# Four banks for half 1's expert sums, relu on ScalarE, and a numerator on VectorE in a two-layer fused kernel

## What was changed

Half 1's nine expert sums rotate through four banks: `outs[1]`, `outs[0]`, and the two ring banks that the hidden tiles no longer use at that time. In `first_bank` and half 0's sums nothing changes. ScalarE makes relu of k and of q from PSUM into SBUF, behind the exponential of each; VectorE's separate cut goes away, and one instruction makes min(exp, 1) + relu from SBUF. Half 0's numerator is made by VectorE behind its scans of k v, half 1's stays on GpSimd. On GpSimd half 1's bias sum stands ahead of half 0's second power, instead of behind half 0's numerator. The order of TensorE's instructions stays as it was.

```diff
+        late_outs = [outs[1], outs[0], ring[0], ring[1]]
+        out_bank = [[outs[o % 2] for o in range(OUTS)], [late_outs[o % 4] for o in range(OUTS)]]
...
 def wait_ring(what, i):
                     if ring[n] is attn_bank[0]:
                         pe.wait_ge(x3_ready[0].sem, x3_ready[0].nth())
+                    else:
+                        last = max(o for o in range(OUTS) if out_bank[1][o] is ring[n])
+                        pe.wait_ge(combined[1].sem, combined[1].nth(last))
...
 def second(h, t):
-                elif j == 0 and n in (OUTS, OUTS + 1):
-                    wait_hidden(HALVES * NT - 1, outs[n % 2])
+                elif j == 0 and h == 1 and o < 4:
+                    wait_hidden(HALVES * NT - 1, out_bank[1][o])
                 elif j == 0:
-                    hb, ob = divmod(n - 2, OUTS)
-                    pe.wait_ge(combined[hb].sem, combined[hb].nth(ob))
+                    pe.wait_ge(combined[h].sem, combined[h].nth(o - (4 if h else 2)))
...
-                last = pe.matmul(outs[n % 2][:, 0:L], ...
+                last = pe.matmul(out_bank[h][o][:, 0:L], ...
...
+            def relus(h, z, which, dst, done):
+                act.wait_ge(z[h].sem, z[h].nth())
+                act.activation(pair(dst[h]), qkv_bank[h][which][:, 0:D], ACT.Relu).then_inc(done[h].sem, 1)
...
-            exps(0, k_z, 1, k_low, k_exp)
-            exps(0, q_z, 0, q_low, q_exp)
+            exps(0, k_z, 1, k_exp_t, k_exp)
+            relus(0, k_z, 1, k_relu_t, k_relu)
+            exps(0, q_z, 0, q_exp_t, q_exp)
+            relus(0, q_z, 0, q_relu_t, q_relu)
...
             def combine(h, o):
-                bk = outs[(h * OUTS + o) % 2][:, 0:L]
+                bk = out_bank[h][o][:, 0:L]
...
-            def cut(h, low, exp, done):
-                dve.wait_ge(exp[h].sem, exp[h].nth())
-                dve.tensor_scalar(pair(low[h]), pair(low[h]), 1.0, None, ALU.min).then_inc(done[h].sem, 1)
-
-            def elu1(h, bk, low, phi, cut_done, done):
-                dve.wait_ge(cut_done[h].sem, cut_done[h].nth())
-                dve.scalar_tensor_tensor(out=pair(phi[h]), in0=bk[:, 0:D], scalar=0.0, in1=pair(low[h]), op0=ALU.max, op1=ALU.add).then_inc(done[h].sem, 1)
+            def elu1(h, low, low_done, high, high_done, phi, done):
+                dve.wait_ge(low_done[h].sem, low_done[h].nth())
+                dve.wait_ge(high_done[h].sem, high_done[h].nth())
+                dve.scalar_tensor_tensor(out=pair(phi[h]), in0=pair(low[h]), scalar=1.0, in1=pair(high[h]), op0=ALU.min, op1=ALU.add).then_inc(done[h].sem, 1)
...
+            def numerator(h):
+                dve.wait_ge(q_ready[h].sem, q_ready[h].nth())
+                dve.wait_ge(kv_scanned[h].sem, kv_scanned[h].nth(2 * CT - 1))
+                dve.tensor_tensor(pair(num[h]), pair(q_phi[h]), pair(kv_state[h]), ALU.mult).then_inc(num_ready[h].sem, 1)
...
             keys(0)
-            cut(0, q_low, q_exp, q_min)
             key_sums(0)
             queries(0)
             combine(1, 0)
             combine(1, 1)
             inverses(0)
             values(0)
+            numerator(0)
             combine(1, 2)
             attend(0)
...
             key_sums(1)
-            cut(1, q_low, q_exp, q_min)
             queries(1)
...
             rstd(0, 1)
+            x1_plus_bias(1)
             rstd(1, 0)
-            numerator(0)
-            x1_plus_bias(1)
             rstd(2, 0)
```

More of the change, by code:

```diff
@@ L146, in program @@
         mix, mix_t = halves("mixture", [P, L]), halves("mixture_turned", [P, P])
-        k_low, k_phi, kv, q_low, q_phi, k_state, kv_state, qk, num, inv, o_t = (
-            halves(n, [P, CT, P]) for n in ("k_low", "k_phi", "kv", "q_low", "q_phi", "k_state", "kv_state", "q_k", "numerator", "inverse_wide", "attn_turned"))
+        k_exp_t, k_relu_t, k_phi, kv, q_exp_t, q_relu_t, q_phi, k_state, kv_state, qk, num, inv, o_t = (
+            halves(n, [P, CT, P]) for n in ("k_exp", "k_relu", "k_phi", "kv", "q_exp", "q_relu", "q_phi", "k_state", "kv_state", "q_k", "numerator", "inverse_wide", "attn_turned"))
         rden = halves("inverse_denominators", [P, HEADS])
@@ L214, in program @@
             S2(n) for n in ("mix_turn", "mix_copied", "up_z", "y2_ready", "x2_ready", "x2_turn", "x2_copied"))
-        k_z, v_z, q_z, k_exp, q_exp, k_min, q_min, k_ready, q_ready, kv_ready, kv_scanned = (
-            S2(n) for n in ("k_z", "v_z", "q_z", "k_exp", "q_exp", "k_min", "q_min", "k_ready", "q_ready", "kv_ready", "kv_scanned"))
+        k_z, v_z, q_z, k_exp, q_exp, k_relu, q_relu, k_ready, q_ready, kv_ready, kv_scanned = (
+            S2(n) for n in ("k_z", "v_z", "q_z", "k_exp_done", "q_exp_done", "k_relu_done", "q_relu_done", "k_ready", "q_ready", "kv_ready", "kv_scanned"))
         qk_ready, num_ready, den_z, den_max, den_inv, inv_wide, inv_turn, o_ready, attn_z, x3_ready, x3_turn, x3_copied = (
@@ L408, in second @@
                     pe.wait_ge(idle_done.sem, idle_done.nth())
-                elif j == 0 and n in (OUTS, OUTS + 1):
-                    wait_hidden(HALVES * NT - 1, outs[n % 2])
+                elif j == 0 and h == 1 and o < 4:
+                    wait_hidden(HALVES * NT - 1, out_bank[1][o])
                 elif j == 0:
-                    hb, ob = divmod(n - 2, OUTS)
-                    pe.wait_ge(combined[hb].sem, combined[hb].nth(ob))
+                    pe.wait_ge(combined[h].sem, combined[h].nth(o - (4 if h else 2)))
                 if e < 0:
                     pe.wait_ge(sw2_ready.sem, sw2_ready.nth())
-                    pe.matmul(outs[n % 2][:, 0:L], hid[h][:, t, :], sw2_tenth[:], start=True, stop=False)
+                    pe.matmul(out_bank[h][o][:, 0:L], hid[h][:, t, :], sw2_tenth[:], start=True, stop=False)
                     pe.wait_ge(gate_copied[h].sem, gate_copied[h].nth())
                     pe.wait_ge(idle_done.sem, idle_done.nth())
-                    pe.matmul(outs[n % 2][:, 0:L], rest_t[h][:], idle_rows[:], start=False, stop=True).then_inc(out_z[h].sem, 1)
+                    pe.matmul(out_bank[h][o][:, 0:L], rest_t[h][:], idle_rows[:], start=False, stop=True).then_inc(out_z[h].sem, 1)
                     return
-                last = pe.matmul(outs[n % 2][:, 0:L], hid[h][:, t, :], w[:, EW2[e] + j * P:EW2[e] + (j + 1) * P],
+                last = pe.matmul(out_bank[h][o][:, 0:L], hid[h][:, t, :], w[:, EW2[e] + j * P:EW2[e] + (j + 1) * P],
                                  start=j == 0, stop=j == HID[e] // P - 1)
@@ L833, in _ @@
                 ffn(0, i)
-            exps(1, k_z, 1, k_low, k_exp)
-            exps(1, q_z, 0, q_low, q_exp)
+            exps(1, k_z, 1, k_exp_t, k_exp)
+            relus(1, k_z, 1, k_relu_t, k_relu)
+            exps(1, q_z, 0, q_exp_t, q_exp)
+            relus(1, q_z, 0, q_relu_t, q_relu)
             ffn(0, 4)
@@ L979, in combine @@
                 ins.then_inc(combined[h].sem, 1)
-            def cut(h, low, exp, done):
-                dve.wait_ge(exp[h].sem, exp[h].nth())
-                dve.tensor_scalar(pair(low[h]), pair(low[h]), 1.0, None, ALU.min).then_inc(done[h].sem, 1)
-            def elu1(h, bk, low, phi, cut_done, done):
-                dve.wait_ge(cut_done[h].sem, cut_done[h].nth())
-                dve.scalar_tensor_tensor(out=pair(phi[h]), in0=bk[:, 0:D], scalar=0.0, in1=pair(low[h]), op0=ALU.max, op1=ALU.add).then_inc(done[h].sem, 1)
+            def elu1(h, low, low_done, high, high_done, phi, done):
+                dve.wait_ge(low_done[h].sem, low_done[h].nth())
+                dve.wait_ge(high_done[h].sem, high_done[h].nth())
+                dve.scalar_tensor_tensor(out=pair(phi[h]), in0=pair(low[h]), scalar=1.0, in1=pair(high[h]), op0=ALU.min, op1=ALU.add).then_inc(done[h].sem, 1)
             def keys(h):
-                cut(h, k_low, k_exp, k_min)
-                elu1(h, qkv_bank[h][1], k_low, k_phi, k_min, k_ready)
+                elu1(h, k_exp_t, k_exp, k_relu_t, k_relu, k_phi, k_ready)
             def key_sums(h):
@@ L1013, in queries @@
             def queries(h):
-                elu1(h, qkv_bank[h][0], q_low, q_phi, q_min, q_ready)
+                elu1(h, q_exp_t, q_exp, q_relu_t, q_relu, q_phi, q_ready)
                 dve.wait_ge(q_ready[h].sem, q_ready[h].nth())
```

## The program it belongs to

```python
x = layernorm(x + gated_recurrence(x))
x = layernorm(x + experts(x))          # 8 experts, top 2, hidden 128..512, all experts computed
x = layernorm(x + linear_attention(x))
x = layernorm(x + hadamard_ffn(x))

# linear_attention
q, k, v = split(x @ w_qkv)             # 16 heads of 16
q, k = elu(q) + 1, elu(k) + 1          # = min(exp(z), 1) + max(z, 0)
running_kv   = decay_scan(k * v)
running_ksum = decay_scan(k)
den = clip(sum(q * running_ksum, head), 1e-6)
out = (q * running_kv / den) @ w_out
```

## Where the time went without the edit

| what | value |
|---|---|
| time, median of 3 runs | 88.26 us (88.23 to 88.44) |
| the profiled execution | 88.21 us, span of its slowest core 86.3 us |
| spans of all cores | 85.2 to 86.3 us, granted clock 0.98 to 1.00 |
| TensorE matmul busy | 78.8 us (91%) |
| VectorE busy | 58.5 us (68%) |
| ScalarE busy | 39.7 us (46%) |
| GpSimd busy | 9.1 us (11%) |
| chain that ended last | PE 69%, ACT 12%, DVE 11% |
| cut of q to 1, half 0 (VectorE, at 44.01 us) | 0.28 us |
| a table load of ScalarE (at 41.63 us) | 1.28 us |
| half 1's bias sum on GpSimd (at 48.87 us) | 0.73 us |

### Profiler output for the unedited kernel

One profiled execution on the slowest core, in us unless ns is written; L12 is line 12 of the kernel. 1 busy time (PEld: TensorE's weight loads), 2 busy tenths in 40 slices (PEclk: granted clock), 3 DMA queues, 4 the chain that ended last, 5 costly groups with the idle time before them and its releaser, 6 DMA issues.

```text
span 86.3 us, 1657 instructions; the slowest of 8 cores (85.2 to 86.3 us)
## 1 busy us (share of the span) xinstructions
PE 78.8 (91%) x586; PEld 68.9 (80%) x586; DVE 58.5 (68%) x205; ACT 39.7 (46%) x112; POOL 9.1 (11%) x24
## 2 busy tenths in 40 slices
PE   5999989999989999999999798899999999999910
PEld 3799925566789999998996695799998969999910
DVE  0184679998998686866888678266996652629570
ACT  4405996999139664889921010215223022212810
POOL 6000002302100200002000602020003020002000
PEclk9999999999999999999999999999999999999996
DMA  0999999999999840000000000000000000000012
GB/s 3 233 170 250 280 292 314 326 335 334 322 342 319 296 175 8 0 0 0 0 0 0 0 8 0 0 4 0 0 8 0 0 0 0 0 0 0 0 61 61
DMA packets 2617, 8.93 MB, mean 103 GB/s; under 512 B 425, under 2 KB 818, under 8 KB 2226
## 3 DMA queue, kind: packets, MB, share of 16 engines
q1 hardware_dynamic: 2322, 8.38, 32.2%
q10 hardware_dynamic: 288, 0.46, 1.8%
HBM read 8.57 MB, written 0.26 MB: 102 GB/s over the span
## 4 chain that ended last, share of the span: by engine, by line
PE 69%; ACT 12%; DVE 11%; issue 3%; POOL 1%; DVEq 0%
PE bank L500 16%; PE bank L422 10%; PE bank L397 8%; PE bank L294 7%; PE bank L523 4%; PE bank L463 3%; ACT L709 3%; PE bank L517 2%; PE bank L440 2%; PE bank L487 2%; PE bank L308 2%; PE bank L287 2%; PE bank L335 2%; ACT L756 1%; ACT L689 1%
## 5 line engine op out<-in xcount | busy, mean ns | idle before, releaser
L737 ACT ACTIVATE expert_hidden<-bank,vectors_sb 128x128 f32<-128x128 f32 x42 | 13.2, 375 | 5.8 <-PE bank L397 5.4
L500 PE MATMUL bank<-x_turned,weights_sb 128*128 128x128 f32 x128 | 15.6, 275 | 0.0
L500 PEld LDWEIGHTS bank<-x_turned,weights_sb 128*128 128x128 f32 x128 | 15.2, 192 | 0.2
L422 PE MATMUL bank<-weights_sb,expert_hidden 128*128 128x128 f32 x80 | 12.8, 281 | 0.8 <-DVE mixture L977 0.5
L397 PE MATMUL bank<-gelu_h,weights_sb 128*128 128x128 f32 x84 | 13.0, 279 | 0.2 <-ACT gelu_h L728 0.2
L422 PEld LDWEIGHTS bank<-weights_sb,expert_hidden 128*128 128x128 f32 x80 | 10.6, 191 | 1.7 <-issue 1.6
L397 PEld LDWEIGHTS bank<-gelu_h,weights_sb 128*128 128x128 f32 x84 | 11.2, 191 | 0.7 <-ACT gelu_h L728 0.4
L765 ACT ACTIVATE expert_hidden<-bank 128x128 f32<-128x128 f32 x16 | 4.3, 278 | 14.6 <-PE bank L500 14.4
L294 PE MATMUL bank<-warm 128*128 128x128 f32 (+1 forms) x34 | 9.2, 430 | 0.9 <-DVE warm L1114 0.9
L294 PEld LDWEIGHTS bank<-warm 128*128 128x128 f32 x34 | 6.5, 264 | 2.9 <-issue 2.0
L1033 DVE SCALAR_TENSOR_TENSOR expert_hidden<-expert_hidden,bank 128x128 f32<-128x128 f32 x16 | 4.5, 279 | 5.6 <-ACT expert_hidden L765 5.6
(11 more groups left out here) (155 smaller groups left out, 118.4 us busy)
## 6 DMA issues: line engine op xcount, KB each, us to landing
weights_sb<-in_weights SPq DMA_DIRECT2D x3, 1024.0 KB, 21.4
weights_sb<-in_weights SPq DMA_DIRECT2D x4, 512.0 KB, 10.4
weights_sb<-in_weights SPq DMA_DIRECT2D x2, 768.0 KB, 14.5
weights_sb<-in_start SPq DMA_DIRECT2D x1, 400.0 KB, 7.1
weights_sb<-in_start ACTq DMA_DIRECT2D x1, 384.0 KB, 4.5
weights_sb<-in_weights SPq DMA_DIRECT2D x1, 384.0 KB, 16.7
weights_sb<-in_weights SPq DMA_DIRECT2D x1, 264.0 KB, 11.0
weights_sb<-in_start SPq DMA_DIRECT2D x1, 256.0 KB, 5.0
```

The source lines that it names most:

```text
L422: last = pe.matmul(outs[n % 2][:, 0:L], hid[h][:, t, :], w[:, EW2[e] + j * P:EW2[e] + (j + 1) * P], start=j == 0, stop=j == HID[e] // P - 1)
L500: last = pe.matmul(in_ring(h, j)[:, g * P:(g + 1) * P], w[:, col:col + P], x3_t[h][:, kt, :], start=kt == 0, stop=kt == CT - 1)
L737: act.activation(hid[h][:, t, :], first_bank[h * NT + t][:, 0:P], ACT.Gelu, bias=b).then_inc(hid_ready[h].sem, 1)
```

## A guess before measuring

Between 42 and 55 us TensorE's short stops were taken to set the end; 0.5 us at the output product, with hand-overs and slightly earlier denominators, made 0.6 to 0.7 us, kept to the end: 87.65 us, range 87.30 to 88.10.

## Timing with the edit

Run time went down by 0.65%.

The changed kernel takes 87.50 us (median of 21 runs, 87.04 to 88.52), the kernel before 88.06 us in the same comparison (21 runs, 87.77 to 88.92). The ratio is 0.9935, 95% interval 0.9917 to 0.9952: by the ratio 0.57 us less, by the medians 0.56. The ratios leave out two slow runs, one of 88.52 us of the changed kernel and one of 97.17 us with relu alone. The spans of the cores are 84.7 to 85.6 us (85.2 to 86.3 before), the granted clock 0.99 to 1.00 (0.98 to 1.00 before).

What follows compares the result with a forecast made beforehand.

Steps and rivals of the forecast that it cites:

- The stop at the fifth sum goes: Half 1's expert sums: with four banks the 0.52 us stop between third and fifth sum was to vanish.
- The output product comes 0.5 us earlier, bound by VectorE and TensorE alike at 49.3 us: Half 0's attention output product: start near 49.3 instead of 49.82, VectorE at about 49.3 and TensorE at 49.30; 0.5 us.
- Two hand-overs of 0.11 us, before the fourth and the eighth sum, go as well: Half 1's expert sums: two further hand-overs of 0.11 us were to vanish.
- Relu delays k by 0.08 us, and the missing cut leaves VectorE ahead: Ahead of the scans: relu delays k by 0.08 us; q's cut saves 0.28, some 0.2 on the chain.
- The bias sum on GpSimd moves into idle time: GpSimd: the bias sum was to move into idle time; no size was given.
- Half 1's cheaper elu brings nothing, as TensorE has no gap to give behind 55 us: Half 1, behind 55 us: no gain from the cheaper elu, TensorE being busy 10.00 of 10.00 us.
- Slower ends: Relu needing its own table: three loads of 1.28 us, denominators about 3.5 us later, kernel about 91.5 us; slower overall 0.08.
- The milder one: Half 0's attention output product: VectorE, carrying the numerator between additions, holds it, and the gain shrinks to 0.2 us.

## Review

### Why the prediction came out right, and where its steps did not

The predicted time was 87.65 us, 0.61 less than the 88.26 known then; measured is 0.56 us less (87.50 against 88.06), by the ratio 0.57.

The last layer norm's statistics come 0.60 us earlier; 0.28 of it is the pair of waits below, 0.11 the four banks by themselves, and 0.21 to 0.22 relu.

**The main cause** is that two waits ahead of half 0's attention output product were taken away together: the fifth expert sum's wait for its bank, and VectorE's wait for GpSimd's numerator. VectorE's residual (the addition of x) behind that product shows it, counted from ScalarE's table load ahead of the attention (medians of the 8 cores): with both waits gone, and the old elu kept, it starts at 8.81 us, before at 9.09, so 0.28 us. Neither does it alone. With four banks as the only change it starts at 9.09 as before, since TensorE then stood 0.54 us at the output product. With relu and VectorE's numerator but two banks it starts at 9.10, against 9.04 with relu as the only change, so there the numerator's move cost 0.06. Four banks bring another 0.11 us by themselves, behind that product: from the residual to half 1's up product it is 3.77 or 3.78 us in all four kernels with four banks and 3.89 in all three with two. Together that is 0.39 us: with four banks and the numerator on VectorE, and the old elu, the last layer norm's statistics came 39.96 us after the table load, 40.35 before. The rest, 0.21 to 0.22 us, is relu's (40.13 with relu as the only change), and 0.17 of it arises in half 1.

**The stop at the fifth sum goes**: right. The chain before held 0.52 us between the third and the fifth sum; after, the five tiles run as one stretch of 1.28 us.

**The output product comes 0.5 us earlier, bound by VectorE and TensorE alike at 49.3 us**: right for its start and for VectorE, wrong for TensorE and for what it is worth. In the chains it starts 49.82 - 41.63 = 8.19 us after the table load before and 49.15 - 41.52 = 7.63 after, 0.56 less. VectorE is the later one: TensorE had done its sums at 48.88 and waited 0.27 us. The prediction gave the fifth sum's stretch the 0.91 us that it took after its stop (49.30 is 7.67 us after the table load); without the stop the five tiles took 1.28 us instead of 0.61 + 0.91, and TensorE was there at 7.36. And an earlier start was not an equally earlier result. The output product in the chains, with VectorE's residual behind it in the timelines, before:

```profile
49.82 0.87 PE bank L487 x4
```

```profile
50.72 0.42 DVE L913 TENSOR_TENSOR x_sum<-bank,x_tok 128x256 f32<-128x256 f32 x1 [0.28 <-PE bank L487]
```

and after:

```profile
49.15 1.10 PE bank L491 x4
```

```profile
50.28 0.43 DVE L925 TENSOR_TENSOR x_sum<-bank,x_tok 128x256 f32<-128x256 f32 x1 [0.57 <-PE bank L491]
```

The product takes 1.10 us in the four kernels in which TensorE had stood before it, and 0.86 or 0.87 in the three in which it came straight from the sums. So of the 0.56 us of its start 0.23 were lost in its length, and the residual comes 0.33 us earlier. This is the term of the sum that was mis-sized: 0.5 was counted, 0.33 came.

GpSimd's product of 128x256 took 0.72 us, VectorE's 0.43. The Trainium skill, "GPSIMD Engine Reference", section "Engine selection", puts GpSimd at about half of VectorE's speed for such products of two tiles; the trace shows a ratio of 1.7.

**Two hand-overs of 0.11 us, before the fourth and the eighth sum, go as well**: right for the eighth, wrong for the fourth. The one before the fourth sum lies ahead of the output product, where the chain now goes over VectorE, so nothing came on top of the product's earlier start: with four banks as the only change the residual was at 9.09 us as before. The one before the eighth is the only stop at a bank that the chain before shows behind the product, and there 0.11 us came, with four banks in every kernel. VectorE's addition of the last sum in the timelines, before and after:

```profile
53.57 0.29 DVE L973 TENSOR_TENSOR mixture<-bank,mixture 128x128 f32<-128x128 f32 x1 [0.22 <-PE bank L420]
```

```profile
53.02 0.29 DVE L985 TENSOR_TENSOR mixture<-bank,mixture 128x128 f32<-128x128 f32 x1
```

Before, VectorE stood 0.22 us for TensorE ahead of it. After, the addition follows 0.11 us behind the addition of the eighth sum (52.57 + 0.34 = 52.91), which stands in VectorE's queue behind x3's normalization, and that waits for GpSimd's power. TensorE had done its sums at 52.56, 0.46 us ahead of it, so the 0.11 us are what VectorE allowed, and a still faster TensorE would bring nothing here. Whether another order of VectorE's work would gain more was not tried.

**Relu delays k by 0.08 us, and the missing cut leaves VectorE ahead**: right in direction, small in size. From the table load VectorE's elu instruction for k starts at 2.04 us before (43.67 - 41.63) and 2.06 after (43.58 - 41.52), the first k scan at 2.58 and 2.52, and the denominators' product in the chains at 4.15 and 4.09, where 0.12 us of gain was counted (0.2 for the cut less 0.08). Relu starts 0.28 us behind the exponential, not 0.38, since ScalarE overlaps two instructions.

**The bias sum on GpSimd moves into idle time**: right. Half 1's starts at 29.7 us instead of 48.87, and no engine waits for it in either trace.

**Half 1's cheaper elu brings nothing, as TensorE has no gap to give behind 55 us**: wrong. It brought 0.17 us, nearly a third of the result: from half 1's up product to its residual it took 12.97 or 12.98 us with the old elu and 12.81 with relu, whatever the banks and the numerator were. TensorE's transposes of the inverses waited for ScalarE's wide inverses. The weight loads show it. Before:

```profile
64.17 1.08 PEld L500 LDWEIGHTS bank<-x_turned,weights_sb 128*128 128x128 f32 x8
65.38 0.20 PEld L477 LDWEIGHTS bank<-weights_sb,inverse_wide 128*128 128x128 f32 x2
```

and ScalarE's inverses with the transposes in the chain of waits, before:

```profile
64.91 0.42 ACT L760 ACTIVATE inverse_wide<-inverse_denominators 128x256 f32<-128x256 f32 x1 [0.93 <-DVE inverse_denominators L1022]
```

```profile
65.44 0.38 PE bank L477 x2
```

After, the inverses, the products' stretch and the weight loads in the timeline, and the transposes in the chain:

```profile
63.62 1.08 PEld L504 LDWEIGHTS bank<-x_turned,weights_sb 128*128 128x128 f32 x8
...
63.83 1.05 PE L504 MATMUL bank<-x_turned,weights_sb 128*128 128x128 f32 x8
...
64.09 0.42 ACT L768 ACTIVATE inverse_wide<-inverse_denominators 128x256 f32<-128x256 f32 x1 [0.67 <-DVE inverse_denominators L1036]
...
64.61 0.25 PEld L481 LDWEIGHTS bank<-weights_sb,inverse_wide 128*128 128x128 f32 x2
```

```profile
64.88 0.22 PE bank L481 x2
```

Before, the inverses end at 65.33, and their weight load starts at 65.38, 0.13 us after the last load of the products ended (64.17 + 1.08 = 65.25): it is no longer hidden under them, and the transposes hold the chain for 0.38 us. After, it starts at 64.61, before the last load of the products ends (63.62 + 1.08 = 64.70) and under products that end at 64.88, and the transposes take 0.22. They hold the chain for 0.38 or 0.39 us in all three kernels with the old elu and for 0.22 in all four with relu. The busy row had hidden this: matmuls were busy 10.00 of 10.00 us from 60 to 70 us, weight loads 9.09. After, from 59.5 to 69.5 us, it was 10.00 and 9.20: their share hardly tells either. The Trainium skill, "Perfetto Trace Analysis", section "Identifying the Most-Contended Engine", warns that matmul busy time doesn't tell how close TensorE is to its limit, and says to look at the weight loads; the trace agrees on the first, and for the second it took the row's gap, not its share.

So the sum was near for a reason that was partly luck: 0.6 to 0.7 us was expected ahead of the up product, where 0.44 came (0.33 up to the residual, 0.11 behind it), and nothing in half 1's attention, where 0.17 came. What was gained at the up product was kept to the end, as forecast: behind half 1's residual it is 14.40 us to the last statistics before and after.

**Slower ends**: relu brought no table load (three before, three after); the forecast of about 3.5 us for three more was somewhat under their sum (3 x 1.28 = 3.84). The milder one, that VectorE holds the output product, is what happened in kind: TensorE waits 0.27 us for it, but at a gain of 0.44 us at the up product and not 0.2.

### What to carry to other kernels

A stop at a buffer is worth only the distance to the next wait behind it; ask which engine the product after it waits for, and price both together, as a pair of small changes can give what neither gives alone. Read the gain where the result is used, not where the product starts: here 0.56 us at the start were 0.33 at the residual behind it. Moving a product from a slower engine to a faster one helps only if it doesn't delay what the faster engine already owes: with two banks VectorE's numerator stood ahead of the addition for which TensorE waited, and cost 0.06 us. And a stretch in which TensorE is busy all the time can still hold a wait: a late weight load shows as a longer product, so look at gaps in the row of weight loads.

### What the runs showed that was not expected

Two ScalarE instructions on 128x256 float32 from PSUM, each 0.38 us long in the timeline, start 0.28 us apart (42.82 and 43.10). VectorE's elu instruction took 0.42 us for k and 0.40 us for q, from PSUM before and from SBUF after, so reading q and k from SBUF made it no cheaper; the saving came from the cut alone.
